# Where a routing part gets its constants, its first bias and the experts of its tiles

### What is the reference?

```python
# LayerNorm, two graph convolutions with batch norm on 6250 nodes x 256, then:
x = x + _L0_gnn_ref(_layernorm(x), ...)
def _L0_ffn_ref(x, gate_w, gate_b, w1, b1, w2, b2, gamma, beta):   # 16 experts, w1 256x512, w2 512x256
    gate_logits = x @ gate_w + gate_b
    topk_vals, topk_idx = jax.lax.top_k(gate_logits, 2)
    topk_w = jax.nn.softmax(topk_vals, axis=-1)
    h = jax.nn.relu(jnp.einsum('bsh,ehf->bsef', x, w1) + b1)
    expert_out = jnp.einsum('bsef,efh->bseh', h, w2) + b2
    sel = jnp.take_along_axis(expert_out, topk_idx[:, :, :, None], axis=2)
    y = x + jnp.sum(topk_w[..., None] * sel, axis=2)
    mu = jnp.mean(y, axis=-1, keepdims=True)
    return (y - mu) / jnp.sqrt(jnp.var(y, axis=-1, keepdims=True) + EPS) * gamma + beta
x = x + _L0_ffn_ref(_layernorm(x), ...)
```

### What does the change do?

The constants of the routing part (ranks, columns, row numbers, masks, the table of earlier tiles) are made by GpSimd in the gate part, the large ones one step a round between its additions, and cast there by VectorE. The first bias is requested ahead of the large copy, transposed behind the ranks into a bank that the slots use later, and kept by ScalarE. The expert of a tile is found with tiles on partitions: each partition counts the experts whose end lies below its tile, and one product with the identity turns the column into a row. One mask on the sum of the two choices replaces two masks on the parts. The declarations of the moved tiles are left out here, as are the small constants' removed lines.

```diff
+                step = Chain(pool, s_pool)
                 pool.memset(gw[:], 0.0).then_inc(s_pad, 1)
+                pool.iota(rank_i[:], pattern=[[-1, NE]], base=NE, channel_multiplier=0).then_inc(s_ready, 1)
+                pool.iota(column_i[:], pattern=[[1, SLOT_COLUMNS]], base=0, channel_multiplier=0).then_inc(s_ready, 1)
+                pool.iota(row_i[:], pattern=[[0, 1]], base=1, channel_multiplier=1).then_inc(s_ready, 1)
+                pool.iota(spare_i[:], pattern=[[0, SPARES], [P, DUMMY]], base=2 * NPAD + 1, channel_multiplier=1).then_inc(s_ready, 1)
+                step(pool.memset(m.valid[:], 1.0))
+                pool.affine_select(out=m.valid[:, NT - 1:NT], in_=m.valid[:, NT - 1:NT], compare_op=ALU.is_gt, fill=0.0, base=LAST,
+                                   pattern=[[0, 1]], channel_multiplier=-1).then_inc(s_ready, 1)
                 pool.wait_ge(s_bet, 16)
                 for b in range(NB):
                     n = tiles_of(b)
                     pool.wait_ge(s_x1, b + 1)
                     pool.tensor_tensor(m.x1b[:, 2 * b:2 * b + n, :], x1[b % RING][:, 0:n, :],
                                        bet[:].unsqueeze(1).to_broadcast([P, n, D]), ALU.add).then_inc(s_x1b, 1)
+                    if b == 1:
+                        step(pool.memset(m.below[:], 1.0))
+                        step.later(pool.affine_select(out=m.below[:], in_=m.below[:], compare_op=ALU.is_gt, fill=0.0, base=0,
+                                                      pattern=[[1, P]], channel_multiplier=-1))
+                        step.later(pool.memset(m.all_ones[:], 1.0))
+                    if b == 3:
+                        step.later(pool.memset(m.slot_lo[:], 255.0))
+                        step.later(pool.memset(m.slot_hi[:], 255.0))
+                    if b == 5:
+                        step(pool.memset(m.earlier[:], 0.0))
+                    if 6 <= b < 5 + CT:
+                        d = b - 5
+                        step(pool.affine_select(out=m.earlier[:, 0:CT, :], in_=m.earlier[:, 0:CT, :], compare_op=ALU.not_equal, fill=1.0, base=-NE * d,
+                                                pattern=[[NE, CT], [1, NE]], channel_multiplier=-1))
+                    if 5 + CT <= b < 5 + 2 * CT:
+                        d = b - (5 + CT)
+                        step(pool.affine_select(out=m.earlier[:, CT:NT, :], in_=m.earlier[:, CT:NT, :], compare_op=ALU.not_equal, fill=1.0, base=NE * d,
+                                                pattern=[[0, NT - CT], [1, NE]], channel_multiplier=-1))
...
+                dve.wait_ge(s_ready, 5)
+                dve.tensor_copy(m.rank[:], rank_i[:]).then_inc(s_constant, 1)
+                dve.tensor_copy(m.column[:], column_i[:]).then_inc(s_constant, 1)
+                dve.tensor_copy(m.row1[:], row_i[:]).then_inc(s_constant, 1)
+                dve.tensor_copy(m.spare[:], spare_i[:].rearrange("p a b -> p (a b)")).then_inc(s_constant, 1)
+                dve.tensor_scalar(m.far[:], m.valid[:], -30000.0, 30000.0, ALU.mult, ALU.add).then_inc(s_constant, 1)
...
+        columns = back[0][:, 0:NE * FF // P]
...
+                sp.dma_start(rows1[:], eb1.rearrange("e (c p) -> (e c) p", p=P)).then_inc(s_b1, 16)
                 sp.dma_start(m.acc[0:NPAD, :], m.rows[0:NPAD, 0:D]).then_inc(s_init, 16)
-                sp.dma_start(rows1[:], eb1.rearrange("e (c p) -> (e c) p", p=P)).then_inc(s_b1, 16)
                 for k in range(4):
                     sp.dma_start(m.ew2[k][:], ew2[:, k * P:(k + 1) * P, :].rearrange("e p f -> p e f")).then_inc(m.s_weights2, 16)
...
-            @block.gpsimd
-            def _(pool):
-                step = Chain(pool, s_pool)
-                pool.iota(rank_i[:], pattern=[[-1, NE]], base=NE, channel_multiplier=0).then_inc(s_ready, 1)
...
-                step(pool.memset(earlier[:], 0.0))
-                for d in range(1, CT):
-                    step(pool.affine_select(out=earlier[:, 0:CT, :], in_=earlier[:, 0:CT, :], compare_op=ALU.not_equal, fill=1.0, base=-NE * d,
-                                            pattern=[[NE, CT], [1, NE]], channel_multiplier=-1))
-                for d in range(CT):
-                    step(pool.affine_select(out=earlier[:, CT:NT, :], in_=earlier[:, CT:NT, :], compare_op=ALU.not_equal, fill=1.0, base=NE * d,
-                                            pattern=[[0, NT - CT], [1, NE]], channel_multiplier=-1))
-                pool.sem_inc(s_earlier, 1)
...
-                dve.wait_ge(s_ready, 10)
-                step(dve.tensor_copy(rank[:], rank_i[:]))
-                step.later(dve.tensor_copy(tile_f[:], tile_i[:]))
-                step.later(dve.tensor_copy(column[:], column_i[:]))
-                step.later(dve.tensor_copy(row1[:], row_i[:]))
-                step.later(dve.tensor_copy(spare[:], spare_i[:].rearrange("p a b -> p (a b)")))
-                step.later(dve.tensor_scalar(far[:], valid[:], -30000.0, 30000.0, ALU.mult, ALU.add))
...
-                for k in range(2):
-                    step(dve.tensor_scalar(one[k][:, NT - 1, :], one[k][:, NT - 1, :], valid[:, NT - 1:NT], None, ALU.mult))
                 step(dve.tensor_tensor(both[:], one[0][:], one[1][:], ALU.add))
+                step(dve.tensor_scalar(both[:, NT - 1, :], both[:, NT - 1, :], valid[:, NT - 1:NT], None, ALU.mult))
                 dve.sem_inc(s_oh, 1)
 
                 dve.tensor_tensor(weight[1][:], top[1][:], top[0][:], ALU.subtract).then_inc(s_diff, 1)
-                dve.wait_ge(s_col, 1)
-                step(dve.tensor_copy(m.b1t[:], columns[:]))
                 dve.wait_ge(s_e, 1)
...
+                step(dve.tensor_scalar(passed[:], end[x][:], row1[:], 0.0, ALU.is_lt, ALU.add, accum_out=expert_column[:]))
+                dve.tensor_scalar(expert_column[:], expert_column[:], float(NE - 1), None, ALU.min).then_inc(s_passed, 1)
 
                 dve.wait_ge(s_mm, 1)
...
-                for first, last in ((0, MH), (MH, MT)):
-                    n = last - first
-                    step(dve.tensor_tensor(done[0:1, 0:n], end[x][0:1, :].unsqueeze(1).to_broadcast([1, n, NE]),
-                                           tile_f[:, first:last].unsqueeze(2).to_broadcast([1, n, NE]), ALU.is_le))
-                    step(dve.reduce_sum(exp_f[:, first:last], done[0:1, 0:n], AX.X))
-                step(dve.tensor_scalar(m.expert[:], exp_f[:], float(NE - 1), None, ALU.min))
...
+                dve.wait_ge(s_expert, 1)
+                step.later(dve.tensor_copy(m.expert[:], expert_ps[0:1, 0:MT]))
                 dve.wait_ge(s_used, DG)
...
                 act.activation(weight[1][:], weight[1][:], ACT.Exp).then_inc(s_e, 1)
+                act.wait_ge(s_col, 1)
+                act.activation(m.b1t[:], columns, ACT.Copy).then_inc(s_kept, 1)
...
-                pe.wait_ge(s_b1, 16)
-                pe.transpose(columns[:], rows1[:], m.ident[0:NE * FF // P, 0:NE * FF // P]).then_inc(s_col, 1)
                 pe.wait_ge(s_oh, 1)
...
                 pe.wait_ge(s_chunk_in, 2)
-                pe.wait_ge(s_earlier, 1)
...
                 last.then_inc(s_mm, 1)
+                pe.wait_ge(s_b1, 16)
+                pe.transpose(columns, rows1[:], m.ident[0:NE * FF // P, 0:NE * FF // P]).then_inc(s_col, 1)
+                pe.wait_ge(s_passed, 1)
+                pe.matmul(expert_ps[0:1, 0:P], expert_column[:], m.ident[:], start=True, stop=True).then_inc(s_expert, 1)
+                pe.wait_ge(s_kept, 1)
                 for g in range(DG):
```

More of the change, by code:

```diff
@@ L65 @@
 GW = 128
+SLOT_COLUMNS = 8 * -(-2 * NT // 8)
+SPARES = -(-MT // DUMMY)
 class Names:
@@ L1198, in gate_stage @@
         s_kept = [sem(f"xn_stored{i}") for i in range(RING)]
+        CT = 7
+        rank_i, column_i = sb("rank_i", [P, NE], 1, I32)[0], sb("column_i", [P, SLOT_COLUMNS], 1, I32)[0]
+        row_i, spare_i = sb("row_no_i", [P, 1], 1, I32)[0], sb("spare_row_i", [P, SPARES, DUMMY], 1, I32)[0]
+        s_pool, s_ready, s_constant = sem("route_pool_step"), sem("route_integers"), sem("route_constants")
         s_w, s_bet, s_zero, s_pad = sem("gate_w_in"), sem("beta_in"), sem("x_gate_tail_zeroed"), sem("gate_w_padded")
@@ L1401, in sb @@
             return ctx.enter_context(nc.sbuf_tensor(name, shape, dt))
[L1403 to L1406, removed]
+        below, all_ones, earlier, valid, far = m.below, m.all_ones, m.earlier, m.valid, m.far
+        rank, column, row1, spare, slot_lo, slot_hi = m.rank, m.column, m.row1, m.spare, m.slot_lo, m.slot_hi
         rest, score = sb("rest", [P, NT, NE]), sb("score", [P, NT, NE])
@@ L1409, in route_stage @@
         both, place = sb("both", [P, NT, NE], BF16), sb("place", [P, NT, NE])
-        chunk, earlier = sb("chunk_counts", [CT * NE, NT // CT, P], BF16), sb("earlier_tiles", [CT * NE, NT, NE], BF16)
+        chunk = sb("chunk_counts", [CT * NE, NT // CT, P], BF16)
         ring = [sb(f"onehot_ring{i}", [P, 8 * P], BF16) for i in range(2)]
@@ L1419, in route_stage @@
```

(13 more changed lines are left out.)

### What did one profiled run look like?

How to read it: one execution, slowest core, us unless ns; L and a number is a source line. 1 busy time by engine, 2 the same in 40 slices (tenths; PEclk the granted TensorE clock), 3 DMA queues, 4 the chain that set the end, 5 groups by cost and what they waited for, 6 DMA issues and landing times. The chain is left out here.

```text
span 2273.7 us, 40245 instructions
## 1 busy us (share of the span) xinstructions
PE 1961.6 (86%) x12388; PEld 1628.5 (72%) x12388; DVE 1146.7 (50%) x2697; ACT 1077.3 (47%) x1864; POOL 476.2 (21%) x409
## 2 busy tenths in 40 slices
PE   1579999999999999789999999996524999999950
PEld 1457777777777777578888888885424999999940
DVE  6667777776776776442222222223557333333348
ACT  0357777777777777552222222222522344444434
POOL 5660000000000000000000000001340666666634
PEclk9999999999999999899999999997966999999975
DMA  3323111111111111332222222222666889889868
GB/s 97 77 94 131 66 52 63 66 52 63 66 52 63 66 52 64 101 126 82 82 82 82 82 82 82 82 68 87 203 204 160 220 215 211 210 211 212 215 166 256
DMA packets 147543, 264.11 MB, mean 116 GB/s; under 512 B 21295, under 2 KB 113709, under 8 KB 147301
## 3 DMA queue, kind: packets, MB, share of 16 engines
q1 hardware_dynamic: 122252, 219.50, 28.4%
q0 software_dynamic: 24864, 40.34, 11.0%
q10 hardware_dynamic: 312, 2.92, 0.4%
HBM read 175.05 MB, written 94.09 MB: 118 GB/s over the span
## 5 line engine op out<-in xcount | busy, mean ns | idle before, releaser
L684 PE MATMUL sum_ps_b<-h,counts 128*128 128x512 f32 x2401 | 653.8, 408 | 0.0
L1167 PE MATMUL sum_ps_p<-h,wide 128*128 128x512 f32 x2401 | 559.6, 393 | 8.5 <-DVE wide L1101 8.5
L1167 PEld LDWEIGHTS sum_ps_p<-h,wide 128*128 128x128 f32 x2401 | 449.2, 189 | 100.8 <-DVE wide L1101 8.9
L684 PEld LDWEIGHTS sum_ps_b<-h,counts 128*128 128x128 f32 x2401 | 423.2, 189 | 71.8
L707 ACT ACTIVATE counts<-group_ps 128x784 fp32r<-128x784 f32 x392 | 323.9, 826 | 201.5 <-PE group_ps L675 201.4
L1249 POOL MEMSET gate_w_sb<- 128x256 f32 x1 | 0.3, 307 | 1405.8 <-POOLq L333 1405.8
L637 DVE TENSOR_TENSOR lo_onehot<-iota,loT 128x1024 bf16<-128x1024 f16 x392 | 267.7, 683 | 0.0
L675 PEld LDWEIGHTS group_ps<-key_onehot,lo_onehot 128*128 128x128 bf16 x3136 | 176.5, 116 | 101.6 <-issue 83.9
L675 PE MATMUL group_ps<-key_onehot,lo_onehot 128*128 128x98 bf16 x3136 | 226.9, 215 | 6.0 <-DVE lo_onehot L637 6.0
L631 DVE TENSOR_TENSOR key_onehot<-key_table,keyT 128x784 bf16<-128x784 f16 x392 | 218.1, 556 | 2.4 <-PE group_ps L675 1.4
L1729 PE MATMUL ye_ps<-ew,hidT 128*128 x904 | 213.7, 379 | 0.0
(11 more groups left out here) (244 smaller groups left out, 2125.6 us busy)
## 6 DMA issues: line engine op xcount, KB each, us to landing
ew_now<-in_L_ffn_w SPq DMA_DIRECT2D x113, 512.0 KB, 4.4
counts<-count_bytes SPq DMA_DIRECT2D x49, 784.0 KB, 3.3
bytes_in<-counts SPq DMA_DIRECT2D x49, 784.0 KB, 4.3
y_parts<-moe_sums SPq DMA_DIRECT2D x48, 256.0 KB, 3.4
ew<-in_L_ffn_w SPq DMA_DIRECT2D x4, 2048.0 KB, 18.4
moe_sums<-zero_row POOLq DMA_DIRECT2D x1, 6784.0 KB, 22.6
z_t<-zt_b SPq DMA_DIRECT2D x49, 128.0 KB, 1.7
zt_in<-z_t SPq DMA_DIRECT2D x49, 128.0 KB, 2.1
```

Source lines behind the costliest of these rows:

```text
L684: last = pe.matmul(s.sum_ps[1 - r][:], counts[1 - r][:, h, :], m.h[:, h, :, :].rearrange("p a d -> p (a d)"), start=(h == 0), stop=(h == N ...
L1167: last = pe.matmul(s.sum_ps[r][:], counts[r][:, h, :], m.h[:, h, :, :].rearrange("p a d -> p (a d)"), start=(h == 0), stop=(h == NT - 1))
```

### What were the times without the change?

| what | value |
|---|---|
| measured time, median of 3 | 2270.09 us |
| profiled execution: own time, span | 2275.46 us, 2273.7 us |
| busy: TensorE, VectorE, ScalarE, GpSimd | 1961.6, 1146.7, 1077.3, 476.2 us |
| gate part, first and last operation | 1569.73 to 1677.34 us |
| routing part, first operation and end of VectorE's last | 1678.26 to 1754.24 us |
| copy of the rows into the sums, 6272 KB: requested at, to landing | 1678.24, 26.7 us |
| request of the first bias on SyncE: began, took | 1678.90, 17.31 us |
| store of the weight columns: requested at, to landing | 1717.0, 17.4 us |
| first gather of the expert part | 1755.99 us |

### What happened to the run time?

The edit saved 0.72% of the run time.

The changed kernel takes 2255.2 us (median of 4, 2253.4 to 2257.1) against 2271.0 for the kernel before on the same chip: a ratio of 0.9928, 95% interval 0.9917 to 0.994, or 15.8 us less. The profiled execution took 2253.41 us with a span of 2251.7.

The account below looks back on a forecast made before the run. The routing part was taken as one VectorE chain, time off it coming off the end nearly one for one unless a transfer finishes last. 2270.1 - 16 + 3 - 2 gives 2255 us, range 2249 to 2262.

Parts of the forecast that it names:

- 16 by shorter steps and waits: Routing part: constants' wait, counts' wait behind the bias transpose, one masking step and the experts' search together save about 16 us.
- 2 by VectorE steps that GpSimd no longer slows: Routing part: VectorE steps that took 1.66 us beside 0.97 while GpSimd made masks win back 2 us.
- 3 us lost in the gate part: Gate part: the moved masks and fills, near 15 us of GpSimd, may slow VectorE's own work, losing 3 us.
- 3.5 us for the constants: Start of routing part: VectorE no longer waits for and casts GpSimd's constants, beginning near 1678.4 instead of 1681.89: 3.5 us.
- 8 for the bias: Routing part: counts no longer wait behind TensorE's bias transpose, from choices ready at 1697.35 until 1705.19: about 8 us.
- 0.6 for a mask: Routing part: one masking step of 16 columns less gives 0.6 us.
- about 4 net for the experts: Routing part: finding the tiles' experts on one partition takes 4.7 us, against about 0.6 for three small steps.
- The mask steps were not stretched: Gate part, rival: large mask steps stretch thirteen rounds by over a microsecond each, store's landing moves: 2271 us; slower 0.04.
- The store of the weight columns: Routing part's end: store lands near 1734, chain ends near 1738, so transfers should just miss being the limit.

### Why was the prediction right?

**The outcome.** The forecast was 18 us less in the routing part (16 by shorter steps and waits, 2 by VectorE steps that GpSimd no longer slows), 3 us lost in the gate part, and so 2255 us; 2255.2 was measured, ratio 0.9928 (0.9917 to 0.994). In the traces the routing part is 18.9 us shorter and the gate part shows no loss. The mechanism held, then; that the time came out to the microsecond is in part luck, because the loss of 3 us did not come and the measured gain, 15.8 us, is 3 us below that of the routing part for a reason that is not known. The main cause is the wait for the first bias. TensorE stood in front of the bias transpose, whose data came 27 us after the routing part began because it was requested behind a 6272 KB copy, and the counts of the choices stood behind that transpose: 8.14 us between choices and counts before, 0.11 after. With only the bias changed (its request, its transpose, and its copy out of PSUM, which ScalarE does now), the routing part became 8.0 us shorter and the kernel took 2262.8 us (ratio 0.9965), about half of the whole gain.

**The terms were taken one by one, but they depend on the first.** 3.5 us for the constants, 8 for the bias, 0.6 for a mask and about 4 net for the experts were added up, and the sum came out because all were changed together. With the bias alone put back, the kernel took 2267.9 us: the choices were ready 12.4 us after the part began instead of 19.1, but the bias still came after 27.7, so the wait grew to 15.6 us and the constants saved nothing. Only the experts' share was left, 3.7 us of the routing part with the bias 0.7 us later than before. For the experts about 4 us net were forecast; with the mask and the experts added to the bias alone the routing part went from 69.7 to 65.1 us, 4.6 less.

**The constants: right, and a little more.** Removing the wait and the casts gave 3.6 us (1678.26 to 1681.89 before, 0.03 after). The steps that had been slow beside GpSimd's masks gave 3.1 with the mask saved, where 2 and 0.6 were forecast; how the 3.1 divide is not shown. With the constants alone put back the routing part was 6.3 us longer and the kernel took 2259.9 us; steps of 784 columns took 1.66 us again while masks ran, and 0.98 without.

Not every step was slowed. In the kernel before, three steps with two inputs in SBUF took 1.66 us and one 1.11 while the large mask steps ran; the reductions, with one input, stayed at 0.97, and two steps with two inputs at 0.97 and 0.98. Those two started 0.01 us ahead of a mask step, and these two mask steps were the longest, 1.87 us. The timeline of the kernel before shows the first such pair, and the VectorE step that came while that mask step ran:

```profile
1689.76 0.98 DVE L1503 TENSOR_TENSOR score<-rest,top 128x784 f32<-128x784 f32 x1
1689.77 1.87 POOL L1485 TENSOR_SCALAR_AFFINE_SELECT earlier_tiles<-earlier_tiles 112x672 bf16<-112x672 bf16 x1
1690.77 1.66 DVE L1504 TENSOR_TENSOR score<-score,rank 128x784 f32<-128x784 f32 x1
```

This bears on a rule of the Trainium skill, page "SBUF — State Buffer", section "SBUF: two separate sides": of a VectorE instruction with two inputs in SBUF and a GpSimd instruction that reads SBUF, the one that starts first keeps the shared ports until it ends, and the other is blocked. The trace agrees: the one that started first took its plain time (0.98 us) and the other grew (the mask step from 1.04 to 1.87 us, the next VectorE step from 0.98 to 1.66).

**The loss in the gate part did not come.** 3 us were taken for the moved masks slowing VectorE's own steps there, as they had in the routing part. The gate part took 107.4 us without them before and 106.2 with them; in kernels with the masks it took 106.2, 104.9 and 104.8, without them 107.4, 104.0 and 105.9. With eleven more large mask steps the gate part took 104.8 us and the kernel 2253.2 us; the gate part is the stronger sign, because in that kernel a transfer ended the routing part (below) and would have hidden up to 1.6 us. The step of the forecast that failed is the slowing of VectorE: its steps in the gate part took within 2% what they had taken before. The groups by line show it (busy us, mean ns), in the kernel before and then in the changed one:

```profile
L1354 DVE TENSOR_TENSOR x<-z_back_ps,x_gate 128x512 f32<-128x512 f32 x24 | 16.6, 691 | 6.3 <-DMA x_gate<-in_x 5.1 <-issue 0.4
L1362 DVE TENSOR_SCALAR xn<-x,ln_mv,ln_rstd 128x256 f32<-128x256 f32 x25 | 11.2, 448 | 0.0
```

```profile
L1392 DVE TENSOR_TENSOR x<-z_back_ps,x_gate 128x512 f32<-128x512 f32 x24 | 16.6, 692 | 4.7 <-DMA x_gate<-in_x 3.8
L1400 DVE TENSOR_SCALAR xn<-x,ln_mv,ln_rstd 128x256 f32<-128x256 f32 x25 | 11.4, 455 | 0.0
```

None of these large steps has two wide inputs in SBUF: the sum reads one from PSUM. The mask steps were not stretched there either (1.04 us, against 1.55 in the routing part before), and with an addition and two mask steps in one round GpSimd still waited 0.82 us for VectorE.

**The transfers: level, not ahead.** The store of the weight columns was forecast to land near 1734, some 4 us ahead of VectorE near 1738. In the changed kernel it was requested at 1712.6 and landed 18.9 us later, at 1731.5, just after VectorE's end at 1731.25. The view of its tile shows it:

```profile
L1489 SPq DMA_DIRECT2D token_rows<-weight_columns x1: 6142/6142/6142, 1712.6 to 1712.6; - x1
...
DMA to landing us min/median/max: 18.9/18.9/18.9
```

The weight columns were ready at 1691.7; the store's request waits on SyncE behind those of the 8 MB of second weights, which took 36.99 us from 1675.61. In the kernel with eleven more mask steps VectorE ended at 1729.8, the store at 1731.4 (1712.7 + 18.7), and the first gather came 3.3 us after VectorE instead of 1.75. By that trace the next microsecond taken from VectorE's chain would be lost to that store.

**What stays open.** The routing part is 18.9 us shorter in the traces and the time 15.8 less. The interval (13.6 to 18.8 us) nearly reaches the larger figure, and the gate part alone varied by 3.4 us between the traces without following the masks, so the 3 us are not assigned to anything. The kernel with eleven more mask steps, which has the whole change in it, took 18.4 us less than the kernel before on its chip, and the profiled execution of the kernel before took 2275.46 us, 4.4 more than its median. Whether the earlier request or the later transpose of the bias would have been enough alone was not tried. Requested late, the bias came 27.7 us after the routing part began, and the one-hot products of the changed kernel start 29.3 us after (1703.66 - 1674.37); requested early, it landed 2 to 3 us after its request, long before the choices were ready. So either may be.

### What carries over to other kernels?

A product that nothing near it needs should not stand ahead of the critical one in an engine's program, and a small load should not be requested behind a large copy: here 32 KB landed 27 us after the copy's request, not 2 or 3 us after its own, and the savings ahead of it were swallowed until it moved. The two were changed together here, so the runs do not say which of them was needed. Work that depends on no data belongs where its engine idles in front of another; read that from the idle time per round, and do not carry over the price that it had beside other work: here the same mask step cost 1.55 us in one part and 1.04 in the other. After a chain has been shortened, look at what else must end before the block does: here a 49 KB store is already level with it.

### What did the runs show of the hardware?

The same mask step of GpSimd on 112 x 672 bf16 took 1.04 us in the gate part and 1.55 (median, up to 1.87) beside VectorE's steps of 784 columns, of which some with two inputs in SBUF took 1.66 instead of 0.98: both sides pay. With the constants put back the thirteen masks cost VectorE 3.3 us up to the choices (15.64 against 12.34). Which of two steps pays went by which started first: VectorE's step that began at 1689.76 took 0.98 us and the mask step that began at 1689.77 took 1.87.

A 32 KB load requested directly behind a 6272 KB copy on one queue held the queue for 17.3 to 19.8 us before the next request went out, and landed when the copy did (27 us after the copy's request); requested ahead of it, it landed 2.1 to 3.0 us after its request and cost the queue 0.57 us. The requests behind it were not ahead for that: those of the second weights then held the queue for 36.99 us instead of 20.70, and the store of the weight columns was requested 38.7 us after the part began in the kernel before (1717.0) and 38.3 in the changed one (1712.65).
